# Attention rounds of three score tiles and three quarters of a product, in place of two and a half product

### Which function is being tuned?

```python
q = x @ Wq.T + bq;  k = context @ Wk.T + bk;  v = context @ Wv.T + bv
attn = jnp.einsum('bihd,bjhd->bhij', q, k) * SCALE
attn = jax.nn.softmax(attn, axis=-1)
out = jnp.einsum('bhij,bjhd->bihd', attn, v)
...
x = x + jnp.tanh(g_xattn[0]) * attention(layernorm(x), ctx_768, ...)
x = x + jnp.tanh(g_ffn[0]) * ffn(layernorm(x), ...)   # gate, up, down on fake-quantised values
```

### What was edited?

A round is now three quarters of a key tile's product (384 of 512 queries, cut in two where a key tile ends), three score tiles, and one or two chunks by turns: 17 rounds in a group, of which the first has four score tiles and two chunks and the ninth has all four quarters. Score tiles run 9 ahead of the product. 14 chunks of the second group are done ahead of the first group's product, in place of 12. ScalarE goes through the tiles in one row and copies the finished product out ahead of the tenth tile of the next group, in place of the fifth.

```diff
-EARLY = 12
-SOON = 7
+EARLY = 14
+SOON = 6
+AHEAD = 9
+TILE0 = GH * KT
+VISITS = [3] * 8 + [4] + [3] * 8
+SCORED = [4] + [3] * 16
+MAXED = [2] + [2, 1] * 8
...
+            for i in range(NB * NG * TILE0):
+                n = i // TILE0 - 1
+                if n >= 0 and i % TILE0 == AHEAD:
+                    output_out(n // NG, n % NG)
+                exp_tile(i)
...
+            def product(n, kt, q0, q1):
+                g = n % NG
                 r = rows(kt)
-                if kt == 0:
+                if kt == 0 and q0 == 0:
                     pe.wait_ge(u_ready, n + 1)
-                pe.wait_ge(exp_done, 4 * (KT * n + kt) + 4)
-                c0 = QB // 2 * half
+                pe.wait_ge(exp_done, GH * (KT * n + kt) + GH)
                 for j in range(GH):
-                    mm = pe.matmul(PS[32 * j:32 * j + 32, SCR, c0:c0 + QB // 2], V[0:r, kt, GH * g + j, :],
-                                   probs[0:r, (KT * g + kt) % PRING, j, c0:c0 + QB // 2],
-                                   start=(kt == 0 and half == 0), stop=(kt == KT - 1), skip_group_check=True)
-                if half:
+                    mm = pe.matmul(PS[32 * j:32 * j + 32, SCR, P * q0:P * q1], V[0:r, kt, GH * g + j, :],
+                                   probs[0:r, (KT * n + kt) % PRING, j, P * q0:P * q1],
+                                   start=(kt == 0 and q0 == 0), stop=(kt == KT - 1), skip_group_check=True)
+                if q1 == QT:
                     mm.then_inc(probs_free, 1)
...
+            def visit(n, first, count):
+                while count:
+                    kt, q0 = first // QT, first % QT
+                    q1 = min(QT, q0 + count)
+                    product(n, kt, q0, q1)
+                    first, count = first + q1 - q0, count - q1 + q0
...
+            tile, unit, done = AHEAD, NCH + EARLY, 0
+            for n in range(NB * NG):
+                first = 0
+                for v in range(len(VISITS)):
+                    for u in range(MAXED[v] - 1):
+                        maxima(unit + u)
+                    for i in range(tile, min(tile + 2, NB * NG * TILE0)):
+                        score_tile(i)
+                    maxima(unit + MAXED[v] - 1)
+                    for i in range(tile + 2, min(tile + SCORED[v], NB * NG * TILE0)):
+                        score_tile(i)
+                    tile, unit = tile + SCORED[v], unit + MAXED[v]
+                    visit(n, first, VISITS[v])
+                    first += VISITS[v]
```

More of the change, by code:

```diff
@@ L57 @@
 WARM, WARM_LOAD, WARM_X, WARM_H, WARM_D = 14, 54, 44, 22, 24
-LAG = 2
 PRING = 4
@@ L593, in output_out, with exp_tile @@
                 act.activation(U[:, g % 2, :], PS[:, SCR, :], ACT.Identity).then_inc(u_ready, 1)
-            def exps(b, g, kt, between=None):
-                n = group(b, g)
+            def exp_tile(i):
+                n, kt, j = i // TILE0, i % TILE0 // GH, i % GH
                 r = rows(kt)
[L598 to L604, removed]
+                if j == 0:
+                    act.wait_ge(probs_free, i // GH + 1)
+                act.wait_ge(scores, i + 1)
+                act.activation(probs[0:r, (i // GH) % PRING, j, :], PS[0:r, i % SCR, :], ACT.Exp, scale=SCALE).then_inc(exp_done, 1)
             for r in range(PSLOTS):
                 act.wait_ge(parts_out[r], stored_by(r, len(PARTED)))
[L608 to L622, removed]
+            for i in range(NB * NG * TILE0):
[3 more added lines that the diff above has]
+                exp_tile(i)
+            output_out(NB - 1, NG - 1)
             act.wait_ge(var2, TOK)
@@ L740, in max_chunk, with score_tile @@
                 mm.then_inc(mx_scores, 1)
-            def qk(b, g, kt, j):
-                n = group(b, g)
+            def score_tile(i):
+                n, kt, j = i // TILE0, i % TILE0 // GH, i % GH
+                g = n % NG
                 if kt == 0 and j == 0:
@@ L748, in qk @@
                 r0, p = HALF * (j % 2), j // 2
-                i = GH * (KT * n + kt) + j
                 if i >= SCR:
@@ L753, in qk @@
                           start=True, stop=True).then_inc(scores, 1)
-            def pv(b, g, kt, half):
-                n = group(b, g)
+            def product(n, kt, q0, q1):
+                g = n % NG
                 r = rows(kt)
-                if kt == 0:
+                if kt == 0 and q0 == 0:
                     pe.wait_ge(u_ready, n + 1)
-                pe.wait_ge(exp_done, 4 * (KT * n + kt) + 4)
-                c0 = QB // 2 * half
+                pe.wait_ge(exp_done, GH * (KT * n + kt) + GH)
                 for j in range(GH):
-                    mm = pe.matmul(PS[32 * j:32 * j + 32, SCR, c0:c0 + QB // 2], V[0:r, kt, GH * g + j, :],
-                                   probs[0:r, (KT * g + kt) % PRING, j, c0:c0 + QB // 2],
-                                   start=(kt == 0 and half == 0), stop=(kt == KT - 1), skip_group_check=True)
-                if half:
+                    mm = pe.matmul(PS[32 * j:32 * j + 32, SCR, P * q0:P * q1], V[0:r, kt, GH * g + j, :],
+                                   probs[0:r, (KT * n + kt) % PRING, j, P * q0:P * q1],
+                                   start=(kt == 0 and q0 == 0), stop=(kt == KT - 1), skip_group_check=True)
+                if q1 == QT:
                     mm.then_inc(probs_free, 1)
[L770 to L780, removed]
+            def visit(n, first, count):
[4 more added lines that the diff above has]
+                    first, count = first + q1 - q0, count - q1 + q0
             for chunks, tiles, at0 in (([(0, 0, c) for c in range(NCH)], LATER, FIRST),
@@ L790, in _ @@
             pe.wait_ge(consts, 10)
-            for kt in range(LAG):
-                step(0, 0, kt, None, [])
+            for i in range(AHEAD):
+                score_tile(i)
             wd_i = wint[:, 2].rearrange("p a b -> p (a b)")[:, 0:2 * FF].rearrange("p (a b) -> p a b", a=2)
@@ L837, in extra, with maxima @@
                 mm.then_inc(extra_mm, 1)
[L839 to L860, removed]
+            def maxima(u):
+                n = u // NCH
+                if n < NB * NG:
+                    max_chunk(n // NG, n % NG, u % NCH)
+            ended = {-(-len(VISITS) * (s + 1) // KT) - 1: s for s in range(KT)}
+            tile, unit, done = AHEAD, NCH + EARLY, 0
[8 more added lines that the diff above has]
+                    for i in range(tile + 2, min(tile + SCORED[v], NB * NG * TILE0)):
+                        score_tile(i)
+                    tile, unit = tile + SCORED[v], unit + MAXED[v]
+                    visit(n, first, VISITS[v])
+                    first += VISITS[v]
+                    if n >= NG * (NB - 1) and v in ended:
+                        for _ in EXTRA.get((n % NG, ended[v]), []):
+                            extra(done)
+                            done += 1
             pe.wait_ge(u_free, NB * NG + 2)
```

### What does the profiler show before the change?

The page is one execution under the profiler, slowest core; times in us unless marked ns, Lnnn a source line. Parts: engine busy times, 40 slices in busy tenths (PEclk is TensorE's granted clock), DMA queues, the critical chain, the costliest instruction groups (busy, mean ns, idle before and its releaser), DMA issues.

```text
span 720.1 us, 14751 instructions
## 1 busy us (share of the span) xinstructions
PE 686.4 (95%) x5986; PEld 313.0 (43%) x5986; DVE 614.0 (85%) x789; ACT 536.7 (75%) x974; POOL 132.4 (18%) x120
## 2 busy tenths in 40 slices
PE   5958999999999999999999999999999999999987
PEld 4823453443434343434434343434334344448474
DVE  5658677899999999998999999999989995579787
ACT  1414337888888888888888888888888886663975
POOL 9913373000000000000000000000000012200755
PEclk7979998999999999999999999999999999999998
DMA  9694359001010001000010101011000001000003
GB/s 258 168 135 154 107 136 164 25 9 28 10 33 10 26 10 31 20 17 23 27 26 10 33 11 25 10 32 23 15 16 10 5 10 50 9 2 1 0 2 117
DMA packets 27262, 32.33 MB, mean 45 GB/s; under 512 B 11997, under 2 KB 18910, under 8 KB 27194
## 3 DMA queue, kind: packets, MB, share of 16 engines
q1 hardware_dynamic: 26122, 29.02, 17.3%
q0 software_dynamic: 560, 2.16, 1.1%
q10 hardware_dynamic: 512, 0.20, 0.2%
HBM read 20.37 MB, written 10.08 MB: 42 GB/s over the span
## 4 chain that ended last, share of the span: by engine, by line
PE 85%; DVE 6%; ACT 5%; DMA 3%; issue 1%; SPq 0%; DVEq 0%; ACTq 0%
PE PS L764 33%; PE PS L752 25%; PE PS L738 14%; PE PS L704 3%; PE PS L822 2%; DVE mx L985 1%; DMA KS<-k_scr 1%; PE PS L717 1%; ACT U L593 1%; PE PS L911 1%; ACT probs L604 1%; PE PS L710 1%; ACT V L652 1%; DVE xn L942 1%; PE PS L690 1%
## 5 line engine op out<-in xcount | busy, mean ns | idle before, releaser
L604 ACT ACTIVATE probs<-PS 128x512 f32<-128x512 f32 (+1 forms) x832 | 448.2, 597 | 78.5 <-PE PS L752 65.8
L985 DVE TENSOR_REDUCE mx<-PS 128x2 f32<-128x1024 f32 x384 | 460.9, 1221 | 40.4 <-PE PS L738 37.2
L764 PE MATMUL PS<-probs,V 128*32 128x256 f32 (+1 forms) x3328 | 263.6, 392 | 0.0
L752 PE MATMUL PS<-QS,KS 64*128 64x512 f32 (+1 forms) x832 | 219.9, 493 | 6.6 <-ACT probs L604 6.2
L738 PE MATMUL PS<-KS,QS 62*128 62x512 f32 (+1 forms) x1024 | 180.0, 369 | 10.9 <-DMA KS<-k_scr 7.3
L752 PEld LDWEIGHTS PS<-QS,KS 64*128 64x128 f32 (+1 forms) x832 | 83.9, 179 | 181.7 <-ACT probs L604 160.5
L764 PEld LDWEIGHTS PS<-probs,V 128*32 128x32 f32 (+1 forms) x3328 | 67.3, 108 | 134.9 <-ACT probs L604 112.9
L738 PEld LDWEIGHTS PS<-KS,QS 62*128 62x128 f32 x1024 | 95.9, 189 | 26.9 <-DVE mx L985 9.9
L517 POOL TENSOR_TENSOR big<-U,R 128x512 f32<-128x512 f32 x15 | 19.2, 1279 | 467.7 <-DMA R<-r_scr 467.7
L717 PE MATMUL PS<-ident 128*128 128x128 f32 x316 | 38.4, 285 | 1.8 <-POOL ident L445 1.8
L717 PEld LDWEIGHTS PS<-ident 128*128 128x128 f32 x316 | 38.0, 201 | 2.6 <-POOL ident L445 1.8
(11 more groups left out here) (151 smaller groups left out, 397.0 us busy)
## 6 DMA issues: line engine op xcount, KB each, us to landing
KS<-k_scr SPq DMA_DIRECT2D x24, 200.1 KB, 10.0
q_scr<-probs SPq DMA_DIRECT2D x16, 256.0 KB
QS<-q_scr SPq DMA_DIRECT2D x32, 128.0 KB, 2.9
k_scr<-probs SPq DMA_DIRECT2D x6, 400.0 KB
x_sb<-in_x SPq DMA_DIRECT2D x4, 512.0 KB, 10.4
QS<-q_scr SPq DMA_DIRECT2D x32, 64.0 KB, 2.3
out<-xn SPq DMA_DIRECT2D x16, 128.0 KB, 1.7
R<-r_scr SPq DMA_DIRECT2D x60, 32.0 KB, 1.8
```

What stands on the lines that cost most here:

```text
L604: act.activation(probs[0:r, (KT * g + kt) % PRING, j, :], PS[0:r, (GH * q + j) % SCR, :], ACT.Exp, scale=SCALE).then_inc(exp_done, 1)
L752: pe.matmul(PS[0:r, i % SCR, :], KR[r0:r0 + HALF, PAIRS * g + p, P * kt:P * kt + r], QR[r0:r0 + HALF, g, p, :], start=True, stop=True).the ...
L764: mm = pe.matmul(PS[32 * j:32 * j + 32, SCR, c0:c0 + QB // 2], V[0:r, kt, GH * g + j, :], probs[0:r, (KT * g + kt) % PRING, j, c0:c0 + QB ...
L985: dve.tensor_reduce(top[:, p, :, t], PS[:, bank:bank + 2, :], AX.X, ALU.max).then_inc(mx_reduced, 1)
```

### How fast was the old version?

| | us |
|---|---|
| time, median of 3 runs | 722.25 (721.75 to 727.75) |
| the profiled execution's own time | 721.93 |
| its span | 720.1 |
| TensorE matmul busy | 686.4 (95%) |
| VectorE busy | 614.0 (85%) |
| ScalarE busy | 536.7 (75%) |
| 240 to 320 us: TensorE / VectorE / ScalarE busy, of 80 | 78.92 / 75.26 / 69.87 |

### What was expected?

TensorE was taken to bound the long middle before, VectorE after: 13.6 us saved in 16 groups, less 2.4 us at the start, gave 11 us off 722. Predicted 711 us, between 699 and 725.

### Did it help?

Faster: a run takes 0.6% less time than it did.

The changed kernel takes 720.05 us (median of 20 runs, 716.73 to 724.92), the kernel before 723.53 us in the same series: ratio 0.994, 95% interval 0.9915 to 0.9964. It is faster, by about 3.5 us; 11 us were forecast. The profiled executions differ by 3.9 us: their spans are 720.1 and 716.2 us.

What follows compares the result with a forecast made beforehand.

Steps and rivals of the forecast that it cites:

- VectorE becomes the limit and lets 0.85 us a group through: Long middle: VectorE's reductions, 30.7 us a group against TensorE's 31.2, become the limit; 0.85 us a group is gained.
- Seventeen rounds in place of 26 save TensorE 1.3 us a group: TensorE's rounds: 3.2 us less in switching, 1.8 us more for lone third score tiles; net 1.3 us less a group.
- The prediction's own costs: TensorE's round: 0.43 us for 256 queries, about 0.23 per chunk or score-tile pair, 0.35 into and out of the product.
- The loss on cut products: TensorE's products cut at a tile's edge: some 0.3 us a group lost, leaving 1.0 of the 1.3 us saved.
- The sum of 26 equal rounds: A group before the change, taken as 26 rounds of about 1.24 us, about 32.2 us.
- the way to 737 us: Strongest opposite case: TensorE waits 0.2 us for a reduction in each of 128 pairs of rounds, 26 us lost; slower 0.13.
- Two more chunks ahead cost 2.4 us at the start: Ahead of the groups, where VectorE leads: the two chunks more cost 2.4 us.
- The same 0.85 us in each of 16 groups: All 16 groups: 0.85 us less in each, 13.6 us together.

### Why was the prediction partly wrong?

The prediction was 711 us, 11 us less than before; measured were 720.05 us against 723.53 us for the kernel before in the same series, a ratio of 0.994, a move of under 1%, which had been given a chance of 0.25. The direction was right, and so was a saving in TensorE's rounds, though of 0.70 us a group where 1.3 had been summed. The main cause of the shortfall was not in the prediction: VectorE's small CAST of a group's maxima now falls into GpSimd's multiplication of U by R, is held until GpSimd is done (1.13 to 1.29 us in place of 0.17), and VectorE, busy for 30 of a group's 32 us, passes most of the loss on to TensorE. That happens in 9 of the 13 full groups, which take 33.0 us and not 32.2, and costs 7.0 us of the profiled execution. With the reciprocal moved one step earlier, so that GpSimd is done or nearly done before the CAST, and nothing else changed, all 13 groups took 32.2 us and the profiled span fell by 7.0 us, to 709.2 (the median by 4.7, to 715.4).

Point by point:

- *VectorE becomes the limit and lets 0.85 us a group through.* This is the step that failed. It compared 30.7 us of reductions with 31.2 us for TensorE, and both sides were off. TensorE's undisturbed group takes 32.16 us: with VectorE's work cut by 12 us a group, the group went from 32.2 only to 32.16, so VectorE, whose whole busy time there is 30.07 us, was not the limit. And what VectorE's small operations may wait for was put at nothing: with the CAST held for 1.0 us the group is 0.8 us longer, while holds of 0.05 to 0.3 us, which remained in 4 of 13 groups with the earlier reciprocal, cost less than 0.1. Of the 11.1 us that the prediction took off 13 full groups, 1.6 came; the hold took 7.0, and the other 2.4 are the undisturbed saving, 0.66 us a group (427.3 to 418.6 us in 13, with the earlier reciprocal) in place of 0.85.

- *What moved the CAST.* Doing 14 chunks of the second group ahead, in place of 12, brought the CAST nearer to the reciprocal, from 7.9 to 5.1 us behind it. GpSimd's multiplication starts 4.9 to 6.1 us behind the reciprocal in both kernels and takes 1.28 us, so the CAST, which came after it, now mostly falls into it. In the old rounds, 14 ahead alone held 8 of 13 CASTs, made the 13 groups 4.0 us longer and the kernel slower by 0.5%. The Trainium skill's page "SBUF — State Buffer", under "SBUF: two separate sides", calls the port pair that VectorE and GpSimd share an exclusive lock, which whichever of the two starts first holds for the whole instruction; on VectorE's side it counts operations in a 2-port mode or with two inputs in SBUF. The trace agrees: the CAST that started 0.06 us behind GpSimd's operation ended 0.04 us behind its end. Whether the CAST ran in such a mode no run shows.

- *Seventeen rounds in place of 26 save TensorE 1.3 us a group, 1.0 after a loss on products cut at a tile's edge.* Right in kind, too large. With VectorE's reductions shortened in both kernels, the old rounds took 32.86 us a group and the new ones 32.16: 0.70 us. The prediction's own costs fit the single rounds: by 0.23 us for a chunk, a pair of score tiles or a lone one, 0.215 a quarter of the product and 0.35 for going into the product and out, a round of two chunks should take 1.92 us and one of one chunk 1.69; the trace has 1.94 and 1.68. The count of the old rounds was wrong: the last key tile's two halves of product ran together, so that there were 25 entries and not 26, which takes 0.35 us off the saving. The loss on cut products isn't there: a product in two pieces lasts 0.86 us and one in a single piece 0.85. That leaves 0.95 by the corrected sum against 0.70 measured. Most of the rest lies in the two rounds of a group with a short chunk: each takes 0.21 us more than others of its kind (1.90 for 1.69, 2.13 for 1.92), and in the old rounds 0.13 more (1.37 for 1.24). The sum of 26 equal rounds, 32.2 us, was also short of the whole group, which takes 32.87; in the step across a group's end TensorE takes 2.98 us, 0.85 more than these costs give, and in the new rounds 2.66, 0.74 more. That all but cancels in the saving, but not where TensorE is compared with VectorE. The Trainium skill's page "TensorEngine Tiling (Array Packing)", under "Tiling Modes", says that a change of tiling mode drains TensorE. The trace agrees as far as it goes: the entry and exit cost shows where 64-row and 32-column matmuls meet, and not between score tiles and chunks, both of 64-row kind, which step on after 0.23 us.

- *The bursts of two chunks may make TensorE wait 0.2 us in each of 128 pairs of rounds (the way to 737 us).* Not with the order of the change, outside the held groups: a pair of rounds took 3.62 us and was forecast at 3.60. With another order, two such rounds next to each other, TensorE did wait: the second took 2.47 us in place of 1.92, and the groups took 32.8 us.

- *Two more chunks ahead cost 2.4 us at the start.* Near by luck: the first group ended 2.9 us later, but with the two chunks alone, in the old rounds, it ended only 1.4 us later (144.85 for 143.43). The rest came with the new first rounds or with the start's clock, which was 0.88 to 0.89 in all three; these were not separated.

- *The same 0.85 us in each of 16 groups.* The last two groups, which have few chunks or none, gave 5.1 us: 0.3 the first and 4.8 the second. Without them the profiled execution would have been 1.3 us longer than before. What the 4.8 us of the last group consist of was not separated.

With VectorE's reductions shortened in both, the old and the new kernel took 713.96 and 702.29 us, one run each: 11.7 us apart. That this is near the forecast 11 is in part luck: the 13 full groups gave 9.2 us where 11.1 were forecast for them, and the last two gave 5.1 where 1.7 were. Neither part of the change was a gain alone: the new rounds with 12 chunks ahead took 727.48 us (ratio 1.003), 14 ahead with the old rounds 727.07 us (1.005), both barely clear of noise. The first was not explained by the hold, which it didn't have. Its groups of 32.9 us leave VectorE idle 0.8 us longer, behind the two short reductions, and TensorE loses most of its time in one round of two chunks, which takes 2.59 us in place of 1.94: there a chunk waits for a reduction that starts late, behind the CAST and the subtraction. With the rounds in another order the groups still took 32.8 us, with the wait in another round. That an order exists in which 12 ahead costs nothing was not shown.

### What carries over to other kernels?

Before the work of a busy engine is put into another order, list its small operations too, and see in the trace which of GpSimd's operations each will then meet: VectorE, busy for 30 of a group's 32 us, gave back only 0.2 us of a wait of 1.0. When a group's time falls into two kinds, compare the busy time of every engine in one of each; the operation whose mean has grown, here from 172 to 808 ns, is the first to look at. And check by a run with that engine relieved which engine sets the pace, since "busy for 30 of 32 us" doesn't tell. A sum of costs per round should also be held against a whole group before it is used: here 26 x 1.24 = 32.2 us stood for a group of 32.9, and the 0.7 us were missing where the two engines were compared.

### What did the runs show of the hardware?

- A CAST of 128 x 32 float32 on VectorE (0.17 us) waited for a GpSimd multiplication of two 128 x 512 tensors (1.28 us) to end, up to 1.29 us in all; in one group the two-input subtraction behind it did (1.16 us in place of 0.19). Each of the nine held operations ended 0.04 to 0.05 us behind the multiplication. Reductions out of PSUM were not held: four of them ran in 4.84 us from 359.89 us on, 1.21 each, across a whole GpSimd multiplication.
- On TensorE, a product of 128 x 32 weights cut into 256 and 128 queries over two key tiles (16 matmuls) took no longer than one of 384 (8 matmuls): 0.86 and 0.85 us.
